# Experts by pairs of tiles, with a copy of the weights as the standing operand, in an attention and mixture-of-experts block

**Profiler page.** How to read it: one execution, slowest core, us unless ns; L and a number is a source line. 1 busy time by engine, 2 the same in 40 slices (tenths; PEclk the granted TensorE clock), 3 DMA queues, 4 the chain that set the end, 5 groups by cost and what they waited for, 6 DMA issues and landing times.

```text
span 372.8 us, 8629 instructions
## 1 busy us (share of the span) xinstructions
PE 365.5 (98%) x2626; PEld 334.7 (90%) x2627; DVE 263.5 (71%) x780; ACT 222.3 (60%) x465; POOL 220.1 (59%) x260
## 2 busy tenths in 40 slices
PE   8999999999999999999989999999999999999995
PEld 7889898898988889898868999999999999888885
DVE  4877697878879887876788975565565565347885
ACT  2774948749395683937546466766766766522221
POOL 3102416777677766756778757677676777716252
PEclk9999999999999999999999999999999999999999
DMA  6998993541707145773669868865655675779994
GB/s 210 382 315 239 285 387 123 199 171 59 304 8 296 71 155 212 268 288 108 222 227 320 289 197 251 283 186 160 190 183 157 207 242 195 270 269 415 415 411 156
DMA packets 44562, 86.93 MB, mean 233 GB/s; under 512 B 6634, under 2 KB 31343, under 8 KB 42737
## 3 DMA queue, kind: packets, MB, share of 16 engines
q1 hardware_dynamic: 36560, 68.02, 53.4%
q0 software_dynamic: 6864, 16.93, 12.2%
q10 hardware_dynamic: 1104, 1.58, 1.2%
HBM read 48.19 MB, written 42.40 MB: 243 GB/s over the span
## 4 chain that ended last, share of the span: by engine, by line
PE 48%; ACT 2%; DMA 2%; DVE 1%; POOL 1%; issue 0%; DVEq 0%; POOLq 0%; ACTq 0%
PE bank L1447 38%; PE bank L1754 4%; PE bank L1780 2%; DMA rows_by_expert<-xn,slot 2%; PE bank L1592 1%; ACT xn L732 1%; ACT prob L763 1%; DVE top_no L1028 0%; DVE dh_lo_early L939 0%; PE bank L1454 0%; ACT pT_hi L713 0%; POOL rstd L601 0%; PE bank L1636 0%; POOL rows_by_expert L622 0%; PE bank L1496 0%
## 5 line engine op out<-in xcount | busy, mean ns | idle before, releaser
L677 POOL DMA_INDIRECT y_by_token<-cy,dest x79 | 77.8, 985 | 33.7 <-issue 19.1
L622 POOL DMA_INDIRECT rows_by_expert<-xn,slot x64 | 63.4, 990 | 22.0 <-issue 20.9
L732 ACT ACTIVATE xn<-x,shift,rstd 128x256 f32 (+1 forms) x58 | 30.2, 591 | 40.9 <-POOL shift L603 37.3
L1447 PE MATMUL bank<-we_hi,cxT_hi 128*128 (+1 forms) x158 | 46.1, 292 | 0.0
L1447 PE MATMUL bank<-we_hi,cxT_lo 128*128 (+1 forms) x158 | 44.5, 281 | 0.0
L1447 PE MATMUL bank<-we_lo,cxT_hi 128*128 (+1 forms) x158 | 44.3, 281 | 0.0
L885 ACT ACTIVATE csilu<-bank 128x256 f32<-128x256 f32 (+1 forms) x40 | 15.2, 382 | 32.3 <-PE bank L1447 31.3
L901 ACT ACTIVATE cy<-bank,gate 128x256 f32<-128x256 f32 x79 | 31.0, 476 | 4.5 <-DMA y_by_token<-cy,dest 1.6
L939 DVE TENSOR_TENSOR chT_lo<-bank,chT_hi 128x512 fp32r<-128x512 f32 (+1 forms) x20 | 13.7, 684 | 26.7 <-ACT chT_hi L713 25.2
L1447 PE MATMUL bank<-v_hi,pT_hi 128*128 128x256 f32 x112 | 32.3, 288 | 0.0
L1447 PE MATMUL bank<-v_lo,pT_hi 128*128 128x256 f32 x112 | 31.6, 283 | 0.0
(11 more groups left out here) (272 smaller groups left out, 1197.5 us busy)
## 6 DMA issues: line engine op xcount, KB each, us to landing
cx<-rows_by_expert SPq DMA_DIRECT2D x76, 130.0 KB
y<-y_by_token SPq DMA_DIRECT2D x16, 512.0 KB, 11.6
we_hi_dram<-we_hi_part SPq DMA_DIRECT2D x7, 768.0 KB, 4.6
x_dram<-x SPq DMA_DIRECT2D x8, 512.0 KB, 3.2
x<-in_L_attn_x SPq DMA_DIRECT2D x7, 512.0 KB, 7.6
x2T_dram<-x2T_a SPq DMA_DIRECT2D x3, 1024.0 KB
we_hi<-we_hi_dram SPq DMA_DIRECT2D x1, 3072.0 KB, 11.0
rows_by_expert<-pads SPq DMA_DIRECT2D x1, 2080.0 KB
```

What stands on the lines that cost most here:

```text
L622: g.indirect_dma_start(rows_by_expert, bass.IndirectOffsetOnAxis(ap=slot[par][:, c:c + 1], axis=0), xn2[par][:, c % NT, :], None).then_inc ...
L677: g.indirect_dma_start(y_by_token, bass.IndirectOffsetOnAxis(ap=dest[m][:, s:s + 1], axis=0), cy[m % 2][:, s, :], None, bounds_check=2 * T ...
L732: last = a.activation(dst[:, j, 0:D], src, ACT.Identity, bias=shift[k][:, j:j + 1], scale=rstd[k][:, j:j + 1])
L1447: last = t_.matmul(dst, l, r, start=(n == 0), stop=(n == 3 * len(terms) - 1))
```

**Starting point.**

| what | value |
|---|---|
| median of 3 runs | 374.79 us (374.68 to 375.24) |
| the profiled execution | 374.58 us, its span 372.8 us |
| PE busy | 365.5 us (98%) |
| DVE, ACT, POOL busy | 263.5, 222.3, 220.1 us |
| granted TensorE clock, in tenths, all slices | 9 (0.999 of full) |
| chain that ended last, share of the bank writes by `product` (L1447) | 38% |

**Reference program.**

```python
x = x + attention(layernorm(x))          # x: (8, 512, 256), no scale of the logits before the softmax
x = x + ffn(layernorm(x))

def ffn(x, Wr, Wg, Wu, Wd, Sg, Su, Sd):  # 4096 tokens, D = 256, E = 16 experts, K = 2, F = 128
    shared = silu(xf @ Sg) * (xf @ Su) @ Sd
    probs = softmax(xf @ Wr)
    topk_p, topk_i = top_k(probs, K)
    cw = zeros((T, E)).at[arange(T)[:, None], topk_i].add(topk_p)
    # every expert: silu(xf @ wg) * (xf @ wu) @ wd, weighted by its column of cw, summed
    return routed + shared
```

**Patch.** After the 16 front tiles the map now has two parts: 22 pairs of tiles (a pair is two neighbouring tiles of one expert; 11 quads of two pairs), then 20 single tiles (5 quads). In a paired quad the gate and up product has the expert's weights as its standing (loaded) operand and the 256 transposed rows of both tiles as the moving one, so the hidden result comes out with the hidden unit on the partitions and `c_ht` is left out; ScalarE and VectorE read it from SBUF. The standing operand is taken from a copy of the expert's gate and up weights, two 128x512 pieces of high part on ScalarE and two of low part on VectorE for each paired quad, issued between the two halves' silu and multiplication of the quad before. The map's arithmetic on VectorE grows, some constants of it are made on GpSimd at the start, the loops over quads are fully unrolled, and the last batch's normalised rows have a buffer of their own (`xn2_last`) instead of sharing one of two with the batch two before it.

```diff
     REST = TILES - E
+    PAIRS = 22
+    SINGLES = REST - 2 * PAIRS
+    FIRST_SINGLE = FRONT + PAIRS // 2
...
+        def w_pair_of(q):
+
+            return [w_pair_a, w_pair_b][q % 2]
 
         y = [place(attn_area, "D", "y0", [P, B, NT, D]), place(late_area, "D late", "y1", [P, B, NT, D])]
...
+        xn2_last = place(attn_area, "over cy1", "xn2_last", [P, NT, XW])
+
+        def xn2_of(i, par):
+
+            return xn2_last if isinstance(i, int) and i == B - 1 else xn2[par]
 
...
@@ -306,12 +340,12 @@
 
         def quads(eng, step):
 
-            for q in range(7):
-                step(q, q % RING, (q + 1) // 3, first=(q == 0))
-            with eng.Fori(0, (QUADS - 8) // RING) as u:
-                for q in range(7, 7 + RING):
-                    step(RING * u + q, q % RING, RING // 3 * u + (q + 1) // 3)
-            step(QUADS - 1, (QUADS - 1) % RING, QUADS // 3, last=True)
+            for q in range(QUADS):
+                step(q, q % RING, (q + 1) // 3, first=(q == 0), last=(q == QUADS - 1))
+
+        def paired(q):
...
         def of_tiles(engine, row, q):
 
-            if isinstance(q, int) and q < FRONT:
+            def loaded(first, n):
+                return nc.values_load_multi_w_load_instructions(
+                    tile_map[0:1, row, first:first + n], engines=[engine], min_val=0,
+                    max_val=PAD_ROW if row == 0 else (E - 1) * WROW,
+                    skip_runtime_bounds_check_because="made from counts that are bounded")[1]
+
+            if q < FRONT:
                 return [[e * REGION, e * WROW][row] for e in range(4 * q, 4 * q + 4)]
-            return nc.values_load_multi_w_load_instructions(
-                tile_map[0:1, row, bass.ds(4 * q - E, 4)], engines=[engine], min_val=0,
-                max_val=PAD_ROW if row == 0 else (E - 1) * WROW,
-                skip_runtime_bounds_check_because="made from counts that are bounded")[1]
+            if not paired(q):
+                return loaded(2 * PAIRS + 4 * (q - FIRST_SINGLE), 4)
+            pair = 2 * (q - FRONT)
+            if row == 1:
+                e = loaded(pair, 2)
+                return [e[0], e[0], e[1], e[1]]
+            one, two = loaded(pair, 2), loaded(PAIRS + pair, 2)
+            return [one[0], two[0], one[1], two[1]]
 
...
-            with sp.Fori(0, (QUADS - 8) // RING) as u:
-                for q in range(7, 7 + RING):
-                    load_quad(RING * u + q, q % RING)
-            load_quad(QUADS - 1, (QUADS - 1) % RING)
+            for q in range(7, QUADS):
+                load_quad(q, q % RING)
             sp.wait_ge(S["x2T_out"], 16 * (B - 3))
             sp.wait_ge(S["ddn"], 2 * EARLY)
+            sp.wait_ge(S["cgu"], 2 * FIRST_SINGLE)
             load_x2T(3)
             load_residual(4)
...
+            position(g.tensor_scalar(in_single[:, :], tile_no[:, :], float(2 * PAIRS), None, ALU.is_ge), 1)
+            position(g.tensor_scalar(second_half[:, :], tile_no[:, :], float(PAIRS), None, ALU.is_ge), 2)
+            position(g.tensor_tensor(halves_before[:, :], second_half[:, :], in_single[:, :], ALU.add), 3)
+            position(g.tensor_tensor(second_half[:, :], second_half[:, :], in_single[:, :], ALU.subtract), 4)
+            position(g.tensor_scalar(halves_before[:, :], halves_before[:, :], float(PAIRS), None, ALU.mult), 5)
+            position(g.tensor_tensor(slot_no[:, :], tile_no[:, :], halves_before[:, :], ALU.subtract), 6)
+            position(g.tensor_scalar(in_pair[:, :], in_single[:, :], -1.0, 1.0, ALU.mult, ALU.add), 7)
+            position(g.tensor_scalar(tile_step[:, :], in_pair[:, :], 1.0, None, ALU.add), 8)
+            position(g.tensor_scalar(taken_step[:, :], in_single[:, :], 2.0, None, ALU.mult), 9)
+            g.memset(pair_end[:, 0:1], 0.0).then_inc(S["pool_step"], 1)
...
+                    dst, done = xn2_of(i, par), "xn2_ready"
+
+                    if not isinstance(i, int) or 2 <= i < B - 1:
                         act.wait_ge(S[f"scattered{par}"], (i - par) * (8 * K * NT))
...
             def c_silu(q, last=False):
                 for h in range(2):
                     n = 1 if last and h else 2
+                    if h and paired(q + 1):
+                        c_weights(q + 1)
                     act.wait_ge(S["cgu"], 2 * q + h + 1)
-                    a.activation(csilu[:, 2 * h:2 * h + n, :],
-                                 bank[2 + h][:, :].rearrange("p (s c f) -> p s c f", s=2, c=2)[:, 0:n, 0, :],
-                                 ACT.Silu).then_inc(S["cs"], 1)
+                    gated = bank[2 + h][:, :].rearrange("p (c s f) -> p s c f" if paired(q) else "p (s c f) -> p s c f", s=2,
+                                                        c=2)
+                    a.activation(csilu[:, 2 * h:2 * h + n, :], gated[:, 0:n, 0, :], ACT.Silu).then_inc(S["cs"], 1)
+
+            pair_columns = {}
+
+            def c_columns(q):
+                if q == FRONT:
+                    act.wait_ge(S["map_ready"], 1)
+                pair_columns[q] = of_tiles(mybir.EngineType.Activation, 1, q)
+
+            def c_weights(q):
+
+                at = pair_columns[q]
+                if q >= FRONT + 2:
+                    act.wait_ge(S["cgu"], 2 * q - 2)
+                else:
+                    act.wait_ge(S["ddn"], 2 * EARLY)
+                for n in range(2):
+                    hi(w_pair_of(q)[:, n, 0, :], we_hi[:, bass.ds(at[2 * n], 2 * D)], "cwh")
 
             def c_h(q, tiles=4):
-                act.wait_ge(S["cth"], q + 1)
+                if paired(q):
+                    act.wait_ge(S["chm"], 2 * q + 2)
+                    hi(chT_hi[:, :, :].rearrange("p s t -> p (s t)"), ch[:, :, :].rearrange("p s t -> p (s t)"), "chh")
+                    return
+                act.wait_ge(S["cth"], q + 1 if q < FRONT else q + 1 - PAIRS // 2)
                 hi(chT_hi[:, 0:tiles, :].rearrange("p s t -> p (s t)"), bank[4][:, 0:tiles * P], "chh")
 
             def c_y(q, m, tiles=4):
 
+                if isinstance(q, int) and q == 1:
+                    act.wait_ge(S["scattered1"], 8 * K * NT * B)
                 if at_least(q, 2):
                     act.wait_ge(S[f"c_out{m % 2}"], 32 * (q - m % 2))
...
             def c_step(q, m, turn, first=False, last=False):
+                if paired(q + 1):
+                    c_columns(q + 1)
...
-            made = [0]
+            made = [3]
...
             def map_counts():
                 chained(v_.tensor_tensor(count[:, :], next_row[:, :], region_start[:, :], ALU.subtract))
                 chained(v_.tensor_scalar(count_i[:, :], count[:, :], -1.0, 0.0, ALU.add, ALU.max))
+                after(v_.tensor_scalar(pairs_i[:, :], count_i[:, :], P.bit_length(), None, ALU.logical_shift_right))
                 chained(v_.tensor_scalar(tiles_i[:, :], count_i[:, :], P.bit_length() - 1, None, ALU.logical_shift_right))
+                after(v_.tensor_copy(pairs_of[:, :], pairs_i[:, :]))
                 chained(v_.tensor_copy(tiles_of[:, :], tiles_i[:, :]))
-                chained(v_.tensor_tensor_scan(tile_end[:, :], ones_e[:, :], tiles_of[:, :], 0.0, ALU.mult, ALU.add))
+                chained(v_.tensor_tensor_scan(pair_scan[:, :], ones_e[:, :], pairs_of[:, :], 0.0, ALU.mult, ALU.add))
+                dve.wait_ge(S["pool_step"], 21)
+                chained(v_.tensor_scalar(pair_end[:, 1:E + 1], pair_scan[:, :], float(PAIRS), None, ALU.min))
+                chained(v_.tensor_tensor(taken[:, :], pair_end[:, 1:E + 1], pair_end[:, 0:E], ALU.subtract))
+                chained(v_.scalar_tensor_tensor(singles_of[:, :], taken[:, :], -2.0, tiles_of[:, :], ALU.mult, ALU.add))
+                chained(v_.tensor_tensor_scan(single_end[:, :], ones_e[:, :], singles_of[:, :], 0.0, ALU.mult, ALU.add))
+
+            def map_slots():
+                after(v_.tensor_scalar(ends[:, :], pair_end[:, 1:E + 1], in_pair[:, 0:1], None, ALU.mult))
+                chained(v_.tensor_scalar(units[:, :], taken[:, :], in_pair[:, 0:1], None, ALU.mult))
+                after(v_.scalar_tensor_tensor(ends[:, :], single_end[:, :], in_single[:, 0:1], ends[:, :], ALU.mult,
+                                              ALU.add))
+                chained(v_.scalar_tensor_tensor(units[:, :], singles_of[:, :], in_single[:, 0:1], units[:, :], ALU.mult,
+                                                ALU.add))
+                chained(v_.tensor_scalar(passed[:, :], ends[:, :], slot_no[:, 0:1], None, ALU.is_le))
 
             def map_tiles():
-                chained(v_.tensor_scalar(passed[:, :], tile_end[:, :], tile_no[:, 0:1], None, ALU.is_le))
-                chained(v_.tensor_reduce(tcol[:, 0:1], passed[:, :], AX, ALU.add))
-                chained(v_.tensor_tensor(passed_tiles[:, :], passed[:, :], tiles_of[:, :], ALU.mult))
-                chained(v_.tensor_reduce(tcol[:, 1:2], passed_tiles[:, :], AX, ALU.add))
```

(143 more changed lines are left out.)

42 lines of the change are left out of this document (22 added, 20 removed).

**Effect.** The kernel now needs 0.58% less time.

The changed kernel takes 372.36 us (median of 14 runs, 371.42 to 375.02), the kernel before 374.83 us (median of 14, 373.72 to 375.98). The ratio is 0.9942, 95% interval 0.9927 to 0.9958: faster by 0.6%, 2.5 us by the medians. The profiled execution took 371.93 us, its span is 370.1 us, 2.7 us less than before. The granted clock is 1.0 throughout.

What follows compares the result with a forecast made beforehand. The prediction took TensorE, never resting, to bound the expert stage, with ScalarE nearly tied in paired quads. Its sum was 374.8 - 3.1 (pairs) - 1.1 (buffer) + 1.5 (map) = 372.1 us; it said 372.3, 8 times in 10 between 370.0 and 375.4.

Steps and rivals of the forecast that it cites:

- the gate and up product costs the same whichever operand stands: Expert stage, TensorE: the product keeps its 24 matmuls of 256 columns, 2.85 us, with either operand standing.
- the paired stage: Eleven paired quads of the expert stage: about 5.3 us each, giving back 11 x 0.28 = 3.1 us.
- the possible 4.8: Expert stage, TensorE: most that eleven paired quads can return without hidden-row transposes, 11 x 0.44 = 4.8 us.
- ScalarE will not let all of that through: Paired quads: ScalarE's 3.91 us plus two 0.62 us copies make about 5.1, nearly tied with TensorE's 5.14.
- the buffer: Last batch's normalised rows: an own buffer removes a scatter wait; about 1.1 of TensorE's 1.2 us idle comes back.
- the map: Ahead of and inside the first quads: some fourteen more small VectorE operations, about 2.5 us, 1.5 on TensorE's path.
- the stages after it are TensorE's too, so they move earlier as a whole: Behind the expert stage: TensorE's stages there move earlier as a whole; no separate term in the sum.

**Why the prediction was right in its sum and wrong in two of its steps.**

The forecast was 372.3 us with 370.0 to 375.4 and 70% for faster by over 0.2%; measured were 372.36 us and a ratio of 0.9942. The main cause of the gain is that eleven quads lose their four transposes of hidden rows on TensorE. The changed kernel with no pairs, all else of the change kept, took 374.99 us, 1.0023 of before; with the pairs but the transposes put back it took 374.38 us. The distance from one quad's row transposes to the next is 5.59 us before, 5.24 after, 5.55 with the transposes back. Of the 3.0 us that the pairs bring by the times, putting the transposes back takes away 2.0; the other 1.0, give or take 0.9, is not explained.

**Right: the gate and up product costs the same whichever operand stands.** 12 down matmuls and 24 of gate and up took 1.42 + 2.84 us before and 4.26 us after.

**Undersized: the paired stage.** I put 3.1 us on it, 0.28 a quad. The trace has 0.35 a quad, 3.84 us of the possible 4.8. The difference of ratios between the kernel with and without pairs, 3.0 us, is what was left of it at the end.

**Wrong: "ScalarE will not let all of that through".** I added up ScalarE's work for a quad, 3.91 + 1.24 us, found it equal to TensorE's 5.14 and took it for the limit. It is indeed busy 45.22 of 50 us there, though that is 4.7 us a quad and not 5.15. But with its weight copies cut from 512 columns to 8 it was busy only 38.42, and the pace stayed at 5.25 us. The missing 0.1 us a quad lay in a chain over two quads: first half of the down product, ScalarE's scaled outputs and hidden high part, VectorE's hidden low part, four gate operations, first multiplication, two copies of low weights (0.76 to 1.03 us), second multiplication, low part of the rows, gate and up of the quad after. It adds up to about 10.4 us against 10.28 for two quads of TensorE. Of the added work only VectorE's copies lie in it. TensorE started five of the gate and up products late, each 0.25 us after VectorE had ended the low part of their rows. With the same copies moved to where VectorE was idle for 1.2 us anyway, none started late and the pace was 5.13 us. A sum of busy time tells what an engine needs at least; it does not tell which engine's added work delays TensorE. VectorE, which I had at 4.5 us a quad and so dismissed (it measured 3.7), was the one.

**About right: the buffer.** I expected 1.1 us. The kernel before with the own buffer alone took 373.79 us against 374.96, a ratio of 0.9969, 1.2 us. The way there was simpler in my sum than in the trace: TensorE starts the last batch's transposes 1.5 us earlier, and with the buffer alone some 0.6 us of the lead is lost again between the second and the third quad.

**Open in size: the map.** I expected 1.5 us on TensorE's path. In the trace, the way from the row transposes of the first quad to those of the sixth takes 29.74 us with the buffer alone and 30.58 with the map and the unrolled loops added but no pairs (29.15 before), so 0.85 us. By the medians it is 1.2 us (374.99 against 373.79), by the ratios 2.0 us, give or take 0.8. That it costs time there fits the trace: VectorE is busy 9.45 of 10 us from 200 to 210 us, and the changed kernel's chain of waits runs through the map's operations. Map and unrolled loops were not tried apart.

**Wrong: "the stages after it are TensorE's too, so they move earlier as a whole".** At the last quad's row transposes the changed kernel leads by 4.06 us, at the end by 2.7. The sum missed GpSimd, which scatters the outputs. It needs 1.29 us from start to start, 5.16 us a quad. Beside a TensorE quad of 5.59 that left 0.4 us of rest; beside 5.13 or 5.24 none or hardly any. ScalarE writes its outputs into two buffers, and with less rest the scatters of a quad start later against TensorE and must land within a shorter time. When the loads for the next stage share the transfer engines, a scatter takes 6.6 us to land; ScalarE then waits 1.44 and 0.92 us, TensorE starts its next product 0.7 us late, and GpSimd starts one quad 6.75 us after the one before instead of 5.16. With this TensorE's lead falls to 3.3 us. From there on it does move as a whole: the next 267 matmuls take 47.3 us in both kernels, and the last store of the output lands 3.3 us earlier (368.1 against 371.4 us). That the loads slow the landing is shown: with them put 14 us later both waits of ScalarE were gone. That the missing rest of GpSimd has its part is argued from the distances only, and the size of the wait varies: with no pairs, at the old pace, ScalarE waited there 0.6 us and TensorE 0.2, with the narrow copies ScalarE 1.0 and 0.4 us and TensorE hardly at all.

The last 0.6 us of the lead is lost behind that landing, where no engine computes: from it to the end of the span the changed kernel takes 2.0 us, the kernel before 1.4. In the other profiled executions this piece is 1.4 us with no pairs and with the transposes back, 1.8 with the buffer alone, and 2.4 with the narrow copies, the later loads or the moved copies. Why it differs is open.

The loads of expert outputs behind the last scatter did not set the end in the changed kernel: its last scatter ends 3.2 us earlier than before and these loads leave 2.6 us earlier, but TensorE waits for nothing behind them. They are close, though. With TensorE another 1.0 us ahead (VectorE's copies moved) the loads left at the same time, 327.14 against 327.17 us, TensorE lost 1.1 us before its last 24 matmuls to VectorE, which adds what was loaded, and the median was 372.33 us. With the loads for the next stage put later, the first load of expert outputs left 2.2 us later and the kernel took 374.22 us.

So the sum was right by luck, because errors met. In the two profiled executions the paired stage gave back 0.7 us more than I said, and buffer and map together gave 0.2 us where I had a loss of 0.4; against these 1.4 us together (0.74 and 0.62) the way to the end took 1.4 us of the lead, where I had nothing. That I said 372.3 us where my sum gave 372.1 had no reason behind it.

**What to carry to other kernels.**

Where an engine gets new work beside a full TensorE, look for the chain that returns to TensorE and ask whether the new work stands inside it: here 0.8 us of copies inside cost 0.1 us a quad, the same copies in an idle gap nothing, and twice 0.6 us on a 90% busy engine outside it nothing either. Before a stage is made shorter, list every engine's shortest possible time for it, the one that issues scatters or stores included; the next slowest (here GpSimd with 5.16 us, against 5.59 of TensorE) bounds the gain in the long run, and what waits for that engine moves by its time, not by TensorE's. Transfers moved out of the way of others must go to a place where nobody waits: here, put 14 us later, they cost 1.5 us.

**What the runs showed of the hardware that I had not expected.**

GpSimd's scatters and VectorE's copies from SBUF to SBUF hold each other up a little. Timeline of the changed kernel, a copy pair on VectorE and the scatters around it:

```profile
242.46 0.92 DVE L1440 CAST w_pair_b<-we_lo 128x512 fp32r x2
```

```profile
241.81 0.98 POOL L735 DMA_INDIRECT y_by_token<-cy,dest  x1 [0.30 <-issue]
243.10 1.13 POOL L735 DMA_INDIRECT y_by_token<-cy,dest  x1 [0.31 <-issue]
244.54 0.98 POOL L735 DMA_INDIRECT y_by_token<-cy,dest  x1 [0.30 <-issue]
```

The scatter that starts while the second copy runs takes 1.13 us instead of 0.98, and the next one starts 1.44 us after it instead of 1.29. Eight of 79 scatters are longer than 1.05 us in the changed kernel, and each of them meets a copy; the kernel before and the changed kernel without pairs have none, the one with the copies moved has three, and the one with the hidden transposes put back sixteen. One copy takes 0.42 us in the median and up to 0.71. The Trainium skill, page "SBUF — State Buffer", section "SBUF: two separate sides", says that a VectorE copy of fp32 from SBUF to SBUF locks GpSimd out of a port pair that they share, so that it cannot write the descriptors of its transfers. The trace agrees in direction; the price here is 0.08 to 0.26 us for each of the eight scatters, 1.2 us in all, and nine more scatters meet a copy and stay at 0.98 to 1.03 us.

VectorE copies 512 columns from SBUF to SBUF in 0.42 us; a subtraction of 512 columns takes it 0.69 us, with one operand in PSUM or with both in SBUF. ScalarE takes 0.62 us for the same copy.
